# A binary convolution block: ScalarE's step reordered, and two kinds of transfer moved between queues

**Trace summary.** The page is one execution under the profiler, slowest core; times in us unless marked ns, Lnnn a source line. Parts: engine busy times, 40 slices in busy tenths (PEclk is TensorE's granted clock), DMA queues, the critical chain, the costliest instruction groups (busy, mean ns, idle before and its releaser), DMA issues. The chain is left out here.

```text
span 506.5 us, 6963 instructions
## 1 busy us (share of the span) xinstructions
PE 461.4 (91%) x2628; PEld 255.2 (50%) x2628; DVE 453.3 (89%) x361; ACT 417.7 (82%) x227; POOL 136.4 (27%) x131
## 2 busy tenths in 40 slices
PE   5999989999999899999999999999999999999670
PEld 2455545555555455555555555555555555555330
DVE  4677998999999999999999999999999999999574
ACT  2676896979999888978998788978998789878963
POOL 0011222223332232233332232333332232334210
PEclk9899999999999999999999999999999999999986
DMA  7999997899999999999999999999999999999997
GB/s 305 427 364 428 426 422 325 325 428 415 423 407 429 425 422 423 395 428 416 431 413 423 426 423 420 404 427 422 432 415 424 426 422 425 412 382 393 429 426 325
DMA packets 24426, 206.83 MB, mean 408 GB/s; under 512 B 3296, under 2 KB 3296, under 8 KB 12512
## 3 DMA queue, kind: packets, MB, share of 16 engines
q1 hardware_dynamic: 12352, 103.95, 50.7%
q0 software_dynamic: 7168, 51.38, 24.2%
q10 hardware_dynamic: 4896, 51.38, 23.9%
HBM read 103.95 MB, written 102.76 MB: 408 GB/s over the span
## 5 line engine op out<-in xcount | busy, mean ns | idle before, releaser
L458 PE MATMUL conv<-packed,signs 128*128 128x392 f16 x2304 | 414.3, 335 | 27.3 <-DVE main L334 17.1
L458 PEld LDWEIGHTS conv<-packed,signs 128*128 128x128 f16 x2304 | 223.3, 98 | 207.7 <-issue 44.1
L627 POOL TENSOR_SCALAR main<-main,t 128x1568 f32<-128x1568 f32 x58 | 95.3, 1643 | 225.4 <-DVE packed L319 218.9
L530 ACT ACTIVATE low_conv<-conv 128x1568 f16<-128x1568 f32 x64 | 94.0, 1468 | 62.0 <-PE conv L458 62.0
L334 DVE SCALAR_TENSOR_TENSOR main<-conv,t,main 128x1568 f32<-128x1568 f32 x64 | 118.3, 1848 | 17.2 <-PE conv L468 17.2
L326 DVE SCALAR_TENSOR_TENSOR main<-low_conv,t,main 128x1568 f32<-128x1568 f16 x64 | 120.8, 1889 | 3.3 <-ACT low_conv L530 3.3
L568 ACT ACTIVATE high<-main,t 128x3136 f32<-128x3136 f32 x32 | 92.7, 2897 | 5.3 <-DVE main L341 5.3
L587 ACT ACTIVATE main<-main,t 128x3136 f32<-128x3136 f32 x30 | 87.0, 2900 | 2.2 <-DVE main L341 1.5
L319 DVE TENSOR_TENSOR packed<-upper,lower 128x1680 f16<-128x1680 f16 x64 | 66.2, 1034 | 11.3 <-PE conv L458 4.2
L341 DVE TENSOR_SCALAR main<-main,t 128x3136 f32<-128x3136 f32 (+1 forms) x37 | 67.5, 1824 | 1.4
L540 ACT ACTIVATE upper<-main,t 128x1624 f16<-128x1624 f32 x31 | 50.9, 1641 | 5.4 <-DMA main<-x 5.4
(11 more groups left out here) (43 smaller groups left out, 20.5 us busy)
## 6 DMA issues: line engine op xcount, KB each, us to landing
main<-x SPq DMA_DIRECT2D x31, 1568.0 KB, 15.1
out<-main ACTq DMA_DIRECT2D x30, 1568.0 KB, 11.6
pass<-x SPq DMA_DIRECT2D x32, 784.0 KB, 12.1
main<-x SPq DMA_DIRECT2D x32, 784.0 KB, 8.4
out<-high POOLq DMA_DIRECT2D x32, 784.0 KB, 8.6
out<-pass POOLq DMA_DIRECT2D x32, 784.0 KB, 12.5
out<-main ACTq DMA_DIRECT2D x4, 784.0 KB, 6.7
main<-w SPq DMA_DIRECT2D x2, 576.0 KB, 8.5
```

The source lines that it names most:

```text
L458: ins = nc.tensor.matmul(conv[b][:, chunk * BANK:chunk * BANK + CHUNK], signs[k][:, tap * P:(tap + 1) * P], window[:, :, 0:SIDE], start=(t ...
L530: nc.scalar.activation(chunk_view(low_conv[b][:, :]), bank_view(b), ACT.Copy, bias=0.0, scale=GRID / RADIX).then_inc(low_ready[k], 1)
L627: return nc.gpsimd.tensor_scalar(part, part, high[:, 1:2], low[:, 1:2], ALU.min, ALU.max)
```

**Starting point.**

| | before |
|---|---|
| measured, median of 3 | 509.69 us (507.74 to 509.82) |
| profiled execution, its own time | 508.29 us |
| its span | 506.5 us |
| mean granted TensorE clock | 0.98 |
| TensorE busy | 461.4 us (91%) |
| VectorE busy | 453.3 us (89%) |
| ScalarE busy | 417.7 us (82%) |
| GpSimd busy | 136.4 us (27%) |
| moved | 206.83 MB, 408 GB/s over the span |

**Task.**

```python
# x: (32, 256, 56, 56) float32; P = 128
x_act, x_idle = x[:, :P], x[:, P:]
out = hardtanh(bn(bconv3x3(x_act, w1), ...bn1) + x_act)     # bconv: signs of input and weights, 3x3, padding 1
x_idle = x_idle + move0_bias[None, :, None, None]
out = channel_shuffle(concatenate([out, x_idle], axis=1))   # interleaves the two halves
x_act2, x_idle2 = out[:, :P], out[:, P:]
out = hardtanh(bn(bconv3x3(x_act2, w2), ...bn2) + x_act2)
x_idle2 = x_idle2 + move1_bias[None, :, None, None]
return channel_shuffle(concatenate([out, x_idle2], axis=1))
```

**Modification.** ScalarE's step c used to be: both signs of image c+1, the move of image c-1, the first rounding, the pass add, the final add of image c-4, the second rounding, the store of image c-4. Now it is: the move of c-1, the mixed load of c-1 (issued by ScalarE on its queue), the lower signs of c+1, the first rounding, the pass add, the final add of c-4, the upper signs of c+2, the second rounding. SP no longer issues the mixed load; it issues the stores of images 0 to 29, each behind the step's loads. TensorE's second convolution does 14 products instead of 16 (four taps) ahead of the first one's take-off; the first keeps 20. GpSimd's lower clip goes ahead of its pass stores. The pass loads and adds stand in tables for the whole run, in slightly other steps, and the loops of SP and ScalarE are written out (no hardware loop). The diff is cut to its core.

```diff
 FILL = 12
+
+FIRST = 14
...
-PASS_HEAD_LOADS = {c: (c + PASS_AT_START - 1,) for c in (1, 2, 3, 4)}
-PASS_LOADS = {5: (8,), 6: (9,), 7: (10,), 9: (11,), 10: (12,), 11: (13,)}
-PASS_LAST_LOADS = {5: (8, 9), 6: (10, 11), 7: (12, 13)}
-PASS_HEAD_ADDS = {1: (0, 1), 2: (2, 3), 3: (4, 5)}
-PASS_ADDS = {4: (6,), 5: (7,), 7: (8,), 8: (9,), 9: (10,), 11: (11,)}
-PASS_LAST_ADDS = {4: (6,), 5: (7,), 7: (8, 9), 8: (10, 11), 9: (12, 13)}
-
-
-def passes(it, c, head, turn, last):
-
-    table = turn if not isinstance(it, int) else last if it else head
-    return [(it * PASS_TURN + k, k % PASS_SLOTS, it + k // PASS_SLOTS) for k in table.get(c, ())]
+PASS_LOADS = {1: (4, 5), 2: (6,), 3: (7, 8), 4: (9,), 5: (10,), 7: (11,), 8: (12,), 10: (13,), 11: (14,),
+    13: (15,), 15: (16,), 16: (17,), 18: (18,), 19: (19,), 21: (20,), 23: (21,), 24: (22,), 26: (23,),
+    27: (24,), 28: (25,), 29: (26, 27), 30: (28, 29), 31: (30, 31)}
+PASS_ADDS = {1: (0, 1), 2: (2, 3), 3: (4, 5, 6), 4: (7,), 5: (8,), 6: (9,), 7: (10,), 9: (11,), 10: (12,),
+    12: (13,), 13: (14,), 15: (15,), 17: (16,), 18: (17,), 20: (18,), 21: (19,), 23: (20,), 25: (21,),
+    26: (22,), 28: (23,), 29: (24,), 30: (25,), 31: (26, 27), 32: (28, 29), 33: (30, 31)}
...
-            def load_mix(it, c):
-                slot, turn = main_slot(it, c)
-
-                sp.wait_ge(moved, image(it, c) + 1)
-                src = x[bass.ds(image(it, c), 1), P:P + HALF, :].rearrange("o i q -> (o i) q")
-                sp.dma_start(main[slot][1::2, :], src).then_inc(mix_in[slot], 16)
+            def store_out(n):
+                slot = n % MAIN_SLOTS
+
+                sp.wait_ge(out_final, n + 1)
+                dst = out[n:n + 1, :, :, :].rearrange("o i (a z) q -> (o i a) z q", z=2)[:, 0, :]
+                sp.dma_start(dst, main[slot][:, :]).then_inc(main_out[slot], 16)
...
-            for it, c in steps(sp.Fori, MAIN_SLOTS, head=MAIN_SLOTS - AHEAD, turns=3, count=IMAGES + 1):
-                peeled = isinstance(it, int) and it == 0
-                leaving = image(it, c - 1)
-                if leaving is not None:
-                    load_mix(it, c - 1)
-                for n, slot, turn in passes(it, c, PASS_HEAD_LOADS, PASS_LOADS, PASS_LAST_LOADS):
-                    load_pass(n, slot, turn, reused=not peeled or n >= PASS_SLOTS)
-                ahead = c + AHEAD_AT_START - 1 if peeled and c < MAIN_SLOTS - AHEAD else c + AHEAD
-                if image(it, ahead) is not None and not (peeled and c == 0) and not (peeled and c < MAIN_SLOTS - AHEAD and ahead >= MAIN_SLOTS):
-                    if peeled and ahead == MAIN_SLOTS - 1:
+                load_pass(c - 2)
+            load_pass(PASS_AT_START - 1)
+
+            it = 0
+            for c in range(IMAGES + 2):
+                for n in PASS_LOADS.get(c, ()):
+                    load_pass(n)
+                ahead = c + AHEAD_AT_START - 1 if c < MAIN_SLOTS - AHEAD else c + AHEAD
+                if image(it, ahead) is not None and c > 0 and not (c < MAIN_SLOTS - AHEAD and ahead >= MAIN_SLOTS):
+                    if ahead == MAIN_SLOTS - 1:
 
                         sp.wait_ge(s_signs[0], 1)
                         sp.wait_ge(s_signs[1], 1)
-                    load_act(it, ahead, reused=not peeled or ahead >= MAIN_SLOTS)
+                    load_act(it, ahead, reused=ahead >= MAIN_SLOTS)
+                if 4 <= c and not in_halves(c - 4):
+                    store_out(c - 4)
...
-            def taps(k, n, first, count):
+            def products(k, n, first, stop):
+
                 b = buffers(k, n)[0]
-                for tap in range(first, first + count):
+                for tap, chunk in list(product(range(TAPS), range(CHUNKS)))[first:stop]:
...
-                    taps(0, now, 0, 5)
+                    products(0, now, 0, 20)
...
-                    taps(1, before, 0, 4)
+                    products(1, before, 0, FIRST)
...
+            def upper_signs(n):
+                slot, turn = n % MAIN_SLOTS, n // MAIN_SLOTS
                 act_engine.wait_ge(act_in[slot], turn * 16 + 16)
-                if reused:
-
-                    act_engine.wait_ge(packed_ready[0], n)
+
+                act_engine.wait_ge(packed_ready[0], n)
                 nc.scalar.activation(rows(upper[0], 1, HROWS + 1), rows(main[slot], 0, HROWS + 1), ACT.Sign,
                                      bias=tiny, scale=LARGE).then_inc(upper_ready[0], 1)
+
+            def lower_signs_of(n):
+                slot, turn = n % MAIN_SLOTS, n // MAIN_SLOTS
+                act_engine.wait_ge(act_in[slot], turn * 16 + 16)
+                act_engine.wait_ge(packed_ready[0], n)
                 nc.scalar.activation(rows(lower[0], 0, HROWS + 1), rows(main[slot], HROWS - 1, HROWS + 1), ACT.Sign,
                                      bias=tiny, scale=LARGE).then_inc(lower_signs, 1)
...
-            for it, c in steps(act_engine.Fori, MAIN_SLOTS, head=4, turns=3):
+            it = 0
+            for c in range(IMAGES + 3):
                 now, leaving, before, last = (image(it, c - d) for d in (0, 1, 2, 3))
-                if image(it, c + 1) is not None:
-                    take_signs(it, c + 1)
-                if isinstance(now, int) and now == 0:
+                if c == 0:
+                    upper_signs(1)
+                    lower_signs_of(1)
 
                     act_engine.wait_ge(s_params, 1)
                 if leaving is not None:
@@ -567,12 +566,20 @@
                     act_engine.wait_ge(clipped[0], leaving + 1)
                     nc.scalar.activation(high_tile[slot][:, :], main[main_slot(it, c - 1)[0]][:, :], ACT.Identity,
                                          bias=high_add).then_inc(moved, 1)
+
+                    act_engine.wait_ge(moved, leaving + 1)
+                    mixed = main_slot(it, c - 1)[0]
+                    src = x[leaving:leaving + 1, P:P + HALF, :].rearrange("o i q -> (o i) q")
+                    act_engine.dma_start(main[mixed][1::2, :], src).then_inc(mix_in[mixed], 16)
+                if c > 0 and image(it, c + 1) is not None:
+                    lower_signs_of(c + 1)
...
-                    if last == IMAGES - 2:
-
-                        act_engine.wait_ge(out_final, ended(done))
-                        store_out(done, main_slot(it, c - 4)[0], 0, SIDE)
...
+                if image(it, c + 2) is not None:
+
+                    upper_signs(c + 2)
                 if before is not None and not is_last(before) and not is_last(now):
                     round_low(1, before, reused=last is not None)
-                if done is not None and not in_halves(done) and not in_halves(last):
-                    act_engine.wait_ge(out_final, ended(done))
-                    store_out(done, main_slot(it, c - 4)[0], 0, SIDE)
...
-                for n in adds.get(c, ()):
-                    pool.wait_ge(pass_added, n + 1)
-                    store_pass(n, n % PASS_SLOTS)
                 if 3 <= c < IMAGES - 1:
                     pool.wait_ge(packed_ready[0], c + 2)
                     clip_lower(c - 3)
+                for n in PASS_ADDS.get(c, ()):
+                    pool.wait_ge(pass_added, n + 1)
+                    store_pass(n, n % PASS_SLOTS)
```

More of the change, by code:

```diff
@@ L3 @@
 from contextlib import ExitStack
+from itertools import product
 IMAGES = 32
@@ L40 @@
 PASS_AT_START = 4
-PASS_TURN = 6
 WARM_UP = 24
@@ L227, in load_act, with load_pass @@
                 sp.dma_start(main[slot][:, :], src).then_inc(act_in[slot], 16)
-            def load_pass(n, slot, turn, reused=True):
-                if reused:
+            def load_pass(n):
+                slot, turn = n % PASS_SLOTS, n // PASS_SLOTS
+                if turn:
                     sp.wait_ge(pass_out[slot], turn * 16)
-                src = x[bass.ds(n, 1), P + HALF:2 * P, :].rearrange("o i (h q) -> (o i h) q", h=2)
+                src = x[n:n + 1, P + HALF:2 * P, :].rearrange("o i (h q) -> (o i h) q", h=2)
                 sp.dma_start(pass_tile[slot][:, :], src).then_inc(pass_in[slot], 16)
-            def load_mix(it, c):
-                slot, turn = main_slot(it, c)
-                sp.wait_ge(moved, image(it, c) + 1)
-                src = x[bass.ds(image(it, c), 1), P:P + HALF, :].rearrange("o i q -> (o i) q")
-                sp.dma_start(main[slot][1::2, :], src).then_inc(mix_in[slot], 16)
+            def store_out(n):
[3 more added lines that the diff above has]
+                sp.dma_start(dst, main[slot][:, :]).then_inc(main_out[slot], 16)
             first = x[0:1, 0:P, :].rearrange("o (a i) q -> (o i) a q", a=2)
@@ L252, in _ @@
                 load_act(0, c, reused=False)
-                load_pass(c - 2, c - 2, 0, reused=False)
-            load_pass(PASS_AT_START - 1, PASS_AT_START - 1, 0, reused=False)
-            for it, c in steps(sp.Fori, MAIN_SLOTS, head=MAIN_SLOTS - AHEAD, turns=3, count=IMAGES + 1):
-                peeled = isinstance(it, int) and it == 0
-                leaving = image(it, c - 1)
```

(41 more changed lines are left out.)

**Effect.** Change in run time: +8.0%.

The changed kernel took 550.04 us (median of four, 547.38 to 550.81) against 508.72 us before on the same chip: 1.0796 times as long, 95% interval 1.0752 to 1.084. The forecast was 503 us.

A forecast was written before the change was run, and what follows sets the result against it. A TensorE-VectorE loop was taken to set the 14.14 us step, with the DMA share at 1.00 close behind. From 509.7 us, 5 for shorter steps and 1.5 at the tail came off: about 503 us, range 496 to 510.

The forecast's parts named there:

- Freed slots should come earlier too, as a store no longer runs against the load behind it: Main tiles on SP's queue: slots freed by stores come earlier, helping main loads land sooner; no size given.
- The rival: SP's queue: loads wait for stores' landings, late upper signs hold the rounding back, 0.3 us a step, 517 us; slower 0.13.
- The shorter step: TensorE-VectorE loop: 14 products instead of 16 ahead of the take-off, 0.15 to 0.2 us for 28 steps, 5 us.
- The forecast's room on the DMA side: DMA in mid-kernel: best slice moves 432 GB/s against 418, leaving about 0.45 us a step.
- the 2.5 us by which main loads had to come earlier: Main loads, for ScalarE's upper signs: they must land some 2.5 us earlier.
- The tail's 1.5 us: Tail: mixed load leaves 2 us earlier after the clip, cutting its 3.19 us wait; 1.5 us counted.

**Why the prediction was wrong.**

Predicted were 503 us (496 to 510) from a kernel of 509.7; it took 550.04 us, against 508.72 for the kernel before on the same chip.

**The cause.** SP issued each finished image's store behind a load that itself waited for the previous store to land. Load and store then went round as one chain, 0.6 us from load to store and 15.7 us from the store's issue to its landing, 16.24 us a step where the kernel before had 14.30. With this order and this queue kept, and the load made to depend on the store two steps back (nine main tiles, four pass tiles), the kernel took 506.29 us; with nothing but the stores back on ScalarE, 510.59 us. Opening the chain on SP alone, with the store issued ahead of the load and still eight tiles, gave 534.07 us: each load then left only behind the next image's store, and a tile's change of image (28.5 to 30 us) still did not fit into the two steps left for it (27.6). So the loss lies in where SP's one program places the stores.

**"Freed slots should come earlier too, as a store no longer runs against the load behind it" failed.** This is the step that turned the sign. The store runs behind the load ahead of it: it landed after 15.7 us instead of 11.6, and it left 5.8 to 11.4 us after the final add of its image, the wait for SP's turn. For image 12 that wait was 10.5 us, where it had been 1.3 us before (253.38 against 252.12 us). With 16.0 us for the store's landing and 11.2 for the next load's, that tile's change of image took 37.7 us (35.4 on average); the schedule leaves two steps of 13.8 us for it, 27.6. Loads did land sooner, 11.0 us instead of 15.1, but that only made up for the slower store: both landings together take 26.7 us in either kernel. The arithmetic was open to a reader of the old trace: a store landed after 11.6 us there, so a ring of 11.6 and 0.6 us had 2 us to spare in a step of 14.3, and the ring now puts the store behind a load of the same size. The Trainium skill, "DMA: Bandwidth & Descriptors", section "Two DMAs through the same engine are not ordered", says that within one queue descriptors start in order; the runs are in line with it, as the second of the pair paid whichever it was (15.7 us for the store behind the load, 8.1 us ahead of it).

**The rival was named and priced too low.** The prediction's strongest way to the other side was this chain, with ScalarE held in front of the upper signs: right in place, as the 73.8 us of waiting there and TensorE's 40.5 us in front of the rounded result (2.2 us before) show. It was put at 0.3 us a step, 517 us; it measured 1.94 us a step. Slower had a chance of 0.13.

**The shorter step came where it could act, but not from the 14 products alone.** Forecast were 0.15 to 0.2 us a step from moving two products behind the take-off (TensorE's removal of the rounded half). Where nothing held it up the step went to 13.8 us, 0.5 us less than before: TensorE was busy 30.00 of 30 us from 60 to 90 us in the changed kernel, and 80.00 of 80 us from 200 to 280 us with nine tiles. With the 14 products kept and ScalarE's old order put back, it was busy 28.93 us from 60 to 90 us, and no step in the middle was shorter than 14.1 us (14.0 in the kernel before). So ScalarE's new order has a part in it; what the 14 products give by themselves is not shown, as no run put the 16 back. With stores on ScalarE's queue and eight tiles nothing was left of it in the end (510.59 us): the step was 14.3 us on average, at 413 GB/s with a share of 1.01. The forecast's room on the DMA side was therefore no fixed figure: with the same share the rate was 413 GB/s in one arrangement and 428 in another.

**ScalarE's order was not the loss.** Putting both signs back at the head of its step, with the stores still on SP, gave 552.65 us. So the 2.5 us by which main loads had to come earlier did not make the 8%. What the old order would give with the stores on ScalarE was not measured.

**The tail's 1.5 us did not come.** The forecast took 2 us from a step in the middle, where the move (ScalarE's copy of the clipped tile) stood behind both signs, and counted 1.5 of them at the tail. For the last image there were none to gain: in the kernel before, too, the move followed the clip at once, and the load of the idle channels behind it left 3.0 us after the clip's end in both kernels (471.07 against 468.03 us, 513.52 against 510.49). VectorE then waited 4.18 us for it, against 3.19 before.

**What a slower step costs TensorE on top.** TensorE waited 2.21 us in front of a take-off at 269.79 us, and from 271.5 to 273.5 us the granted clock was 0.50, the level of 1.2 GHz. Over the run it was 0.958 instead of 0.98, and TensorE's busy time 10.5 us longer with the same 2628 matmuls. This came with the waits. That it added to the loss is not shown: in the 22 steps from 110 to 468 us every store left 0.6 us behind its load, so none of them waited for an engine.

**What to carry to other kernels.**

When a store and a load of the same ring of buffers are issued by one in-order engine, ask what each waits for and what stands behind it. Here the load needed the store just issued, and the ring turned at the store's landing time, 16.2 us a step; with one buffer more it needed the one before that, and the step went at the pace of the data, 13.8 us. The first thing to work out is therefore one round of that ring, 0.6 us from load to store and the store's landing, against the step.

Then add up a buffer's change of hands from the trace (wait before the store, landing, wait before the load, landing) and set it against the steps that the schedule leaves. That sum sorted the runs with ScalarE's new order. Against 27.6 us, two steps, some 26 (stores on another queue) cost 0.25% and 26.8 (the same, load held for one step) 0.6%, both near the noise; 28.5 to 30 (store ahead of the load on one queue) cost 5%, and 35.4 (store behind the load) 8%; 37.5 against the 41.4 of nine tiles cost nothing. The 35.4 holds 8.7 us of waiting that only the ring makes, so it could be read only after the change; the round of the ring could be estimated ahead of it.

**What was not expected of the hardware.**

A DMA share of 1.00 did not mean one rate. From 200 to 280 us it stood at 1.01 both with stores on ScalarE's queue, at 413 GB/s, and with nine tiles and stores on SP's queue, at 428 GB/s; in the changed kernel it stood at 0.95 at 366 GB/s. The Trainium skill, "DMA: Bandwidth & Descriptors", section "Where 436 GB/s comes from", puts the ceiling of the on-chip memory's ports at 435 GB/s; the window at 428 GB/s comes within 2% of it. What makes the other arrangement 3.5% slower at the same share stays open.

Longer landings were no sign of trouble. The kernel whose main loads took 19.2 us and stores 18.3 us was the fastest measured (506.29 us), and the one with 11.0 and 15.7 us was 44 us slower.
